# Handing w2 to the kernel already transposed, instead of transposing it on the chip

### What does this kernel compute?

```python
def attn(x, w1, w2, b2, mask):           # 4096 x 4096 weights
    a = einsum('ds,td->st', w1, w2) * mask
    return gelu(einsum('bds,st->bdt', x, a) + b2)
def ffn(x, qweight, scales, zeros, bias):
    w = (qweight * scales + zeros).reshape(O, I)
    return einsum('bsi,oi->bso', x, w) + bias
x = x + 0.5 * ffn(layernorm(x), ...)
x = x + attn(layernorm(x), ...)
x = x + 0.5 * ffn(layernorm(x), ...)
```

### Which lines change?

The w2 matrix comes in transposed (the host does it when it lays out the inputs), in f32. The stage that loads, transposes and stores w2 is gone. The slabs are loaded straight from the f32 input, cast on the way, by GpSimd's queue instead of SyncE's. In the second half, each mv load is one transfer instead of two halves with a semaphore each.

```diff
@@ gpsimd
-                    for r in range(32):
-                        if r >= 2:
-                            g.wait_ge(w2tr, 32 * (r - 1))
-                        g.dma_start(out=qt[:, (r % 2) * D:(r % 2) * D + D],
-                                    in_=w2[r * 128:(r + 1) * 128, :]
-                                    ).then_inc(a_ld[r % 2], 16)
...
-                    for k, (sb, tc, st, Sg) in enumerate(K_TILES):
+                    for qq, (sb, tc) in enumerate(P_PAIRS):
                         if sb not in done_sb:
...
-                        g.wait_ge(p1_ev, k + 1)
+                        if qq >= 2:
+                            g.wait_ge(p1_pe, K_BEFORE[qq - 1])
+                        sl2 = (qq % 2) * NC * 512
                         g.dma_start(
-                            out=amat[Sg * 128:(Sg + 1) * 128,
-                                     tc * 512:(tc + 1) * 512],
-                            in_=aev[:, (k % 2) * 512:(k % 2) * 512 + 512],
-                        ).then_inc(p1_st[k % 2], 16)
-                        if 4 <= k < 36:
-                            qw_load(k - 4)
+                            out=w2t[:, sl2:sl2 + NC * 512]
+                                .rearrange("p (c t) -> p c t", t=512),
+                            in_=w2T.rearrange("(c p) t -> p c t", p=128)
+                                [:, :, tc * 512:(tc + 1) * 512],
+                        ).then_inc(wt_ld[qq % 2], 16)
+                        for k in PAIR_TILES[qq]:
+                            Sg = K_TILES[k][3]
+                            g.wait_ge(p1_ev, k + 1)
+                            g.dma_start(
+                                out=amat[Sg * 128:(Sg + 1) * 128,
+                                         tc * 512:(tc + 1) * 512],
+                                in_=aev[:, (k % 2) * 512:(k % 2) * 512 + 512],
+                            ).then_inc(p1_st[k % 2], 16)
+                            if 4 <= k < 36:
+                                qw_load(k - 4)
@@ sync
                     for qq, (sb, tc) in enumerate(P_PAIRS):
-                        if qq >= 2:
-                            sync.wait_ge(p1_pe, K_BEFORE[qq - 1])
-                        sl2 = (qq % 2) * NC * 512
-                        sync.wait_ge(a_st[0], 256)
-                        sync.wait_ge(a_st[1], 256)
-                        sync.dma_start(
-                            out=w2t[:, sl2:sl2 + NC * 512]
-                                .rearrange("p (c t) -> p c t", t=512),
-                            in_=w2bT.rearrange("(c p) t -> p c t", p=128)
-                                [:, :, tc * 512:(tc + 1) * 512],
-                        ).then_inc(wt_ld[qq % 2], 16)
                         for k in PAIR_TILES[qq]:
@@ vector
-                    for r in range(32):
-                        for blk in range(NC):
...
-                            v.tensor_copy(
-                                asm[:, (r % 2) * D + blk * 128:
-                                    (r % 2) * D + blk * 128 + 128],
-                                ptr[b % 4][:],
-                            ).then_inc(w2ev, 1)
@@ scalar
-                        s.wait_ge(w2ev, 32 * (r + 1))
-                        s.dma_start(out=w2bT.rearrange("(c p) t -> p c t", p=128)
-                                    [:, :, r * 128:(r + 1) * 128],
-                                    in_=asm[:, (r % 2) * D:(r % 2) * D + D]
...
@@ tensor
-                            t.transpose(ptr[b % 4][:],
-                                        qt[:, (r % 2) * D + blk * 128:
-                                           (r % 2) * D + blk * 128 + 128],
-                                        ident_bf[:]).then_inc(w2tr, 1)
@@ second half, sync
                                     sync.dma_start(
-                                        out=mv[:, sl:sl + 16 * 512]
+                                        out=mv[:, sl:sl + NC * 512]
...
-                                    sync.dma_start(
-                                        out=mv[:, sl + 16 * 512:sl + NC * 512]
...
-                                    ).then_inc(mv_ldb[g % 2], 16)
@@ second half, tensor
-                                    if ii == half1:
-                                        t.wait_ge(mv_ldb[g % 2],
-                                                  mv_slot_done(u, p, oc))
@@ host
-    w2 = np.ascontiguousarray(np.asarray(L0_attn_w2, dtype=np.float32))
+    w2T = np.ascontiguousarray(np.asarray(L0_attn_w2, dtype=np.float32).T)
```

More of the change, by code:

```diff
@@ L105, in build_nc @@
     w1 = nc.dram_tensor("w1", [D, D], F32, kind="ExternalInput").ap()
-    w2 = nc.dram_tensor("w2", [D, D], F32, kind="ExternalInput").ap()
+    w2T = nc.dram_tensor("w2T", [D, D], F32, kind="ExternalInput").ap()
     mask = nc.dram_tensor("mask", [D, D], F32, kind="ExternalInput").ap()
@@ L114, in build_nc @@
     y_out = nc.dram_tensor("y_out", [TCORE, D], F32, kind="ExternalOutput").ap()
-    w2bT = nc.dram_tensor("w2bT", [D, D], BF16)
     amat = nc.dram_tensor("amat", [D, D], BF16)
@@ L140, in build_nc @@
     ms_ld = sem1("ms_ld")
[L141 to L144, removed]
+    id_ld = sem1("id_ld")
     wqtr = sem1("wqtr")
@@ L154, in build_nc @@
     mv_ld = semn("mv_ld", 2)
-    mv_ldb = semn("mv_ldb", 2)
     st_out = sem1("st_out")
[L157 to L160, removed]
     with es:
@@ L182, in build_nc @@
                 aev = es_1.enter_context(nc.sbuf_tensor("aev", [128, 2 * 512], BF16))
-                asm = w2t
                 pa = [es_1.enter_context(nc.psum_tensor(f"pa{i}", [128, 512], F32))
@@ L190, in _ @@
                 def _(g):
-                    g.dma_start(out=ident_bf[:], in_=ident_in[:, :]).then_inc(ms_ld, 16)
+                    g.dma_start(out=ident_bf[:], in_=ident_in[:, :]).then_inc(id_ld, 16)
                     w1v = w1.rearrange("(c p) s -> p c s", p=128)
@@ L215, in qw_load @@
                             g.wait_ge(ms, 4)
-                            g.wait_ge(w2tr, 1024)
                         if r >= 2:
@@ L271, in _ @@
                     v.memset(halves_bf[:], 0.5).then_inc(ms, 1)
-                    for r in range(32):
-                        for blk in range(NC):
[L274 to L277, removed]
-                            v.tensor_copy(
-                                asm[:, (r % 2) * D + blk * 128:
-                                    (r % 2) * D + blk * 128 + 128],
-                                ptr[b % 4][:],
-                            ).then_inc(w2ev, 1)
-                    v.wait_ge(ms_ld, 80)
+                    v.wait_ge(ms_ld, 64)
                     v.tensor_scalar_mul(scl_sb[:], scl_sb[:], 0.5).then_inc(ms, 1)
@@ L328, in _ @@
                     for r in range(32):
-                        s.wait_ge(w2ev, 32 * (r + 1))
-                        s.dma_start(out=w2bT.rearrange("(c p) t -> p c t", p=128)
-                                    [:, :, r * 128:(r + 1) * 128],
-                                    in_=asm[:, (r % 2) * D:(r % 2) * D + D]
-                                    .rearrange("p (c t) -> p c t", t=128)
-                                    ).then_inc(a_st[r % 2], 16)
-                    for r in range(32):
                         s.wait_ge(wqev, 32 * (r + 1))
@@ L344, in _ @@
                 def _(t):
[L345 to L351, removed]
-                            t.transpose(ptr[b % 4][:],
-                                        qt[:, (r % 2) * D + blk * 128:
-                                           (r % 2) * D + blk * 128 + 128],
-                                        ident_bf[:]).then_inc(w2tr, 1)
+                    t.wait_ge(id_ld, 16)
                     def wq_transpose_tile(r):
@@ L427, in _ @@
                                     S0, nk = ATT_SC[oc][0], len(ATT_SC[oc])
-                                    h1 = (nk + 1) // 2
-                                    amv = amat.rearrange("(c p) t -> p c t", p=128)
                                     sync.dma_start(
-                                        out=mv[:, sl:sl + h1 * 512]
+                                        out=mv[:, sl:sl + nk * 512]
                                             .rearrange("p (c t) -> p c t", t=512),
-                                        in_=amv[:, S0:S0 + h1,
-                                                oc * 512:(oc + 1) * 512],
+                                        in_=amat.rearrange("(c p) t -> p c t",
+                                                           p=128)
+                                            [:, S0:S0 + nk,
+                                             oc * 512:(oc + 1) * 512],
                                     ).then_inc(mv_ld[g % 2], 16)
-                                    sync.dma_start(
[L437 to L440, removed]
-                                    ).then_inc(mv_ldb[g % 2], 16)
                                 else:
@@ L445, in _ @@
                                         sync.wait_ge(q_st[1], 256)
```

(15 more changed lines are left out.)

### What did one profiled run look like?

One profiled execution on the slowest core, in us unless ns is written; L12 is line 12 of the kernel. 1 busy time (PEld: TensorE's weight loads), 2 busy tenths in 40 slices (PEclk: granted clock), 3 DMA queues, 4 the chain that ended last, 5 costly groups with the idle time before them and its releaser, 6 DMA issues.

```text
span 3319.3 us, 30854 instructions; the slowest of 8 cores (3255.0 to 3319.3 us)
## 1 busy us (share of the span) xinstructions
PE 2042.5 (62%) x9304; PEld 949.1 (29%) x9304; DVE 918.3 (28%) x4419; ACT 168.4 (5%) x157; POOL 83.6 (3%) x144
## 2 busy tenths in 40 slices
PE   1334344740766247655569986688944999567986
PEld 0122222320333123322233432233422334223432
DVE  1233331441666337620040014320003000423000
ACT  0000000000000000000030001200003000221000
POOL 0000000000000000000000000000000000000000
PEclk9999999865877567777868986789975989677988
DMA  9888886699799979895534321414344341141342
GB/s 139 140 143 138 146 144 143 168 176 170 109 190 185 189 119 136 168 218 122 179 96 152 102 72 36 133 51 142 112 143 161 103 151 61 36 135 59 103 134 120
DMA packets 506796, 433.41 MB, mean 131 GB/s; under 512 B 268432, under 2 KB 470960, under 8 KB 496400
## 3 DMA queue, kind: packets, MB, share of 16 engines
q1 hardware_dynamic: 214480, 255.34, 25.2%
q0 software_dynamic: 28992, 108.98, 22.0%
q10 hardware_dynamic: 263168, 67.11, 10.5%
HBM read 441.02 MB, written 91.10 MB: 160 GB/s over the span
## 4 chain that ended last, share of the span: by engine, by line
PE 49%; DMA 22%; another core or an unknown queue 11%; DVE 10%; issue 5%; ACT 2%; DVEq 1%; SPq 0%; ACTq 0%; POOLq 0%
PE ps L547 33%; DMA w2bT<-w2t 11%; PE pa L377 10%; DMA wdqT<-asm 7%; DVE x_sb L627 2%; DMA w2t<-w2bT 2%; DVE hT L613 2%; DVE asm L318 2%; PE ptr L362 2%; DVE h_tmp L602 2%; DMA x_sb<-x_in 2%; PE tr L523 2%; PE ps L557 1%; DVE w2t L278 1%
## 5 line engine op out<-in xcount | busy, mean ns | idle before, releaser
L547 PE MATMUL ps<-mv,hT 128*128 128x512 bf16 x4536 | 1095.9, 408 | 141.6 <-DVE x_sb L627 136.7
L547 PEld LDWEIGHTS ps<-mv,hT 128*128 128x128 bf16 x4536 | 467.1, 104 | 768.7 <-issue 307.6
L377 PE MATMUL pa<-w2t,w1blk 128*128 128x512 bf16 x1760 | 439.2, 415 | 307.5 <-DMA w1blk<-w 258.4
L352 PE MATMUL ptr<-ident_bf,qt 128*128 128x128 bf16 x1024 | 175.9, 266 | 356.1 <-DMA qt<-w 213.6
L627 DVE SCALAR_TENSOR_TENSOR x_sb<-ps,x_sb 128x512 f32<-128x512 f32 x128 | 80.8, 687 | 1003.5 <-PE ps L557 1003.5
L377 PEld LDWEIGHTS pa<-w2t,w1blk 128*128 128x128 bf16 x1760 | 182.6, 105 | 550.7 <-issue 381.5
L523 PE MATMUL tr<-ident_bf,h_tmp 128*128 128x128 bf16 x768 | 130.6, 266 | 254.9 <-DVE h_tmp L602 241.0
L362 PE MATMUL ptr<-ident_bf,wout 128*128 128x128 bf16 x1024 | 163.1, 238 | 192.6 <-DVE asm L318 182.6
L278 DVE COPY w2t<-ptr 128x128 bf16<-128x128 bf16 x1024 | 165.5, 218 | 365.4 <-DMA w2bT<-w2t 271.3
L293 DVE TENSOR_SCALAR wout<-qt,scl_sb,zro_sb 128x128 bf16<-128x128 bf16 x1024 | 231.2, 307 | 0.4 <-issue 0.3
L352 PEld LDWEIGHTS ptr<-ident_bf,qt 128*128 128x128 bf16 x1024 | 106.4, 104 | 425.4 <-issue 399.1
(11 more groups left out here) (34 smaller groups left out, 200.8 us busy)
## 6 DMA issues: line engine op xcount, KB each, us to landing
mv<-wdqT SPq DMA_DIRECT2D x64, 2048.0 KB, 13.9
w2t<-w2bT SPq DMA_DIRECT2D x14, 4096.0 KB, 45.2
w1blk<-w POOLq DMA_DIRECT2D x16, 2048.0 KB, 52.2
qt<-w POOLq DMA_DIRECT2D x32, 1024.0 KB, 15.2
w2bT<-w2t ACTq DMA_DIRECT2D x32, 1024.0 KB, 22.8
qt<-qw POOLq DMA_DIRECT2D x32, 1024.0 KB, 14.6
wdqT<-asm ACTq DMA_DIRECT2D x32, 1024.0 KB, 19.5
x_sb<-x_in SPq DMA_DIRECT2D x8, 2048.0 KB, 18.9
```

What stands on the lines that cost most here:

```text
L352: t.transpose(ptr[b % 4][:], qt[:, (r % 2) * D + blk * 128: (r % 2) * D + blk * 128 + 128], ident_bf[:]).then_inc(w2tr, 1)
L377: ins = t.matmul(pa[k % 2][:], w1blk[:, dc * 1024 + st * 128: dc * 1024 + st * 128 + 128], w2t[:, (qq % 2) * NC * 512 + dc * 512: (qq % 2) ...
L547: t.matmul(psb[j][:], hT[:, ic * 512 + j * 128: ic * 512 + j * 128 + 128], mv[:, sl + ii * 512:sl + ii * 512 + 512], start=(ii == 0), stop ...
```

### How fast was the old version?

| what | value |
|---|---|
| time, median of 2 | 3362.6 us (3305.68 and 3419.53) |
| profiled execution, its own time | 3320.8 us |
| its span, slowest core | 3319.3 us |
| spans of the 8 cores | 3255.0 to 3319.3 us |
| mean granted TensorE clock | 0.810 to 0.818 of full |
| PE, DVE, ACT, POOL busy | 62%, 28%, 5%, 3% |
| first pa matmul (L377) starts | 556.9 us |
| last pa matmul ends, about | 1626 us |

### What happened to the run time?

The kernel now needs 3.9% less time.

The changed kernel takes 3190.6 us (median of 11) against 3317.6 us (median of 10); the ratio after to before is 0.9605, with a 95% interval of 0.9558 to 0.9652. The profiled execution took 3175.3 us, against 3320.8 us before.

A forecast was written before the change was run, and what follows sets the result against it. It took the first 557 us to be paced by DMA transfers, with PE working 176 us. From 3320.8 us it took off 450 for the dropped stage and added 210 for serial slabs: 3080 us, range 2950 to 3210 us.

The forecast's parts named there:

- The saved stage: Start of the kernel: with the w2 stage dropped, the first pa matmul starts near 105 us, not 556.9; 450 us saved.
- The second half's weight loads (mv): Second half: PE never waits for mv loads, so merging their two halves gives about nothing.
- More DMA work: Middle stage: 14 slabs moved to the software queue add about 200 us of DMA time, where DMA was 0.82 busy.
- The added cost: Middle stage: slabs issued only after the previous slab's last tile is evicted, on the software queue; net 210 us added.
- Thirteen loads of 33 to 46 us: Middle stage: thirteen slab loads, each issued after the previous slab's last tile; 430 to 600 us before deductions.
- Slab waits: Deduction from the added cost: the 49.1 us that PE lost on slabs in all before the change goes away.
- Eight of the loads: Middle stage: eight slab loads start beside a tile's 32 transposes or a store wait and hide 10 to 20 us.
- Store waits: Middle stage: perhaps half of DVE's 145.7 us of waits for wdqT stores goes, draining while PE waits.
- My rival: 13 loads of 40 us wholly exposed, store waits stay: 471 us added, about 3340 us; within 2% 0.06, slower 0.02.

### Why was the prediction right in its direction and too low in its time?

**The main cause.** The kernel got faster because the stage that loaded, transposed and stored w2 is gone: the first tile matmul moved from 555.6 to 95.3 us (medians over 8 cores), 460 us. It got faster by only 4% because 334 us of that came back in the next stage, where each slab of w2 is now loaded only after the last tile of the pair before it, with nothing else for TensorE to do, and at twice the bytes read. Kernels with each combination of slab source and issue order give the middle stage (from the first tile matmul to the loads of x that open the second half, median over cores):

| slabs | issued ahead | issued after the pair before |
|---|---|---|
| bf16 from DRAM scratch | 1041.0 us (before) | 1181.5 us (SyncE), 1189.8 us (GpSimd) |
| f32 input, cast on load | 1159.5 us | 1374.8 us (after) |

Serial issue costs 140 us with bf16 slabs and 215 us with f32 slabs; f32 slabs cost 118 us when issued ahead and 193 us when serial (185 us against bf16 slabs serial on the same queue). The two are worth more together; a longer load costs most where nothing hides it. With issue ahead put back alone, everything else as in the changed kernel, it took 2970.3 us, and the same with the second half's weight loads split again 2972.4 us, 0.902 of the kernel before. So the order of issue alone stands between 0.96 and 0.90, and held back more than the change brought.

**The range and the sum.** 3190.6 us lies inside 2950 to 3210 us, 110 us above the 3080 us of the forecast and near the upper end. The 210 us of added cost do not follow from the terms given for it: the middle of 430 to 600 us, less 120 us hidden, 49 us of slab waits and 73 us of store waits, is 273 us. What was measured is 321 us, and two errors of opposite sign, below, partly cancel in it; so the right direction rests on the saved stage, and the nearness of the time in part on luck.

**The saved stage: right.** I had the first tile matmul near 105 us and 450 us saved; it was 95.9 us on the slowest core and 461 us. The first slab landed in 34.35 us, against my 33 us from the rate of the w1 loads.

**The second half's weight loads (mv): right.** I said that merging their halves gives about nothing, as no matmul of the second half waited for one. The second half took 1681.9 us before and 1685.0 us after; with prefetched slabs it took 1671.8 us with split loads and 1677.8 us with merged ones.

**More DMA work: right in size, 200 us forecast.** The stage's DMA work rose from 880 to 1060 us, 180 us. I put it down to the software queue. That was wrong: issued one at a time, bf16 slabs on that same queue landed in 24.7 us, 25.6 us on SyncE's, and the stages were 8 us apart. The Trainium skill says so in "DMA: Bandwidth & Descriptors", section "Issuing engines are not separate DMA queues": transfers from any engine run on the same 16 DMA engines. These two runs agree. What costs is the f32 source with its cast: 41.0 us a slab. The software queue had looked dear in the kernel before (730 us for 108.98 MB, against 836 us for 255.34 MB on the hardware queue) because it carried the casting loads; 58.7 MB of bf16 slabs added only 196 us to it.

**The added cost: the step that went wrong.** I forecast 210 us for the serial slabs; on the slowest cores it was 1394 - 1073 = 321 us. The terms, one by one:

- Thirteen loads of 33 to 46 us, 430 to 600 us in all. PE's idle time before tile matmuls, less what lay before the first, is 748 us, against 283 us before: 465 us more. The three slabs behind a w1 reload cost little (the pieces of the chain are 100.5, 95.9 and 84.6 us, 281 us, with a mean of 94, where the three w1 waits were 258.4 us), the ten others some 46 us each. Together with the 24 us of slab waits that went inside the stage, that is 489 us: within the term.
- Slab waits: I took off 49.1 us. 24.9 of them lay before the first tile matmul, in time that the saved stage had already counted, so this term was 25 us too large.
- Eight of the loads were to hide 10 to 20 us each beside a tile's transposes or a store wait. This fell. PE stood for 49.16 us before a typical one of them, longer than the 39.97 us of the load; the last two slabs, with no dequantization left around them, kept it only 32.9 and 32.6 us. The load is issued behind a qweight load that waits 12.28 us for VectorE, when PE has done its transposes. But that place in line is not the reason either: with the slabs issued ahead of that load, one slab went out 15.1 us sooner and PE started at 293.2 instead of 291.8 us, the slabs' median landing rose from 39.4 to 52.8 us (medians over cores), and the kernel took 3193.9 us. In the changed kernel the DMA engines were full (share 1.05) over those 16 us with a qweight load and the store of transposed weights. 80 to 160 us in my sum were worth nothing.
- Store waits: I took off half of VectorE's 145.7 us of waits for stores of transposed weights. Nearly all went (2.8 us left), and PE's idle time before its weight transposes fell from 192.6 to 50.0 us, 143 us. That term was too small by about 70 us and covers part of the other's fault. It goes with the serial slabs: in the kernel before with bf16 slabs issued one at a time, the same idle time was 47.2 us on core 0, for 144.6 us.

465 less 143 is 322 us, which is what was added. My rival, "loads of 40 us wholly exposed while the store waits stay, 471 us added, 3340 us", had the exposure right and the store waits wrong.

**What was not in the sum.** I reckoned the hidden part from PE's time beside a load, not from what the DMA engines had in hand in that time. The stage average of 0.82 had given no sign of it; by windows the changed kernel's share is 1.05 just before and during a slab wait and 0.36 in the tiles after it, so there was room for a slab under the tiles, where the prefetching kernel loads it, and none just before the wait.

### What carries over to other kernels?

When a stage is taken out and its transfers are handed to another engine's queue, look at where each issue now stands in that engine's program: a double buffer whose load is issued after the last use of the other half is a single buffer. Here issuing one pair ahead was worth 215 us, more than the 123 us that the change itself gained on the median core. Move the issue ahead of compute, not ahead of another load: a slab issued 15 us sooner, in a time when the DMA engines were full, gained nothing. The Trainium skill's "DMA: Bandwidth & Descriptors" (section "Rules for kernel authors") says to issue the DMA early and wait late; the runs agree, with that limit.

### What had not been expected of the hardware

- A load cast from f32 costs more than one of bf16 with the same destination: 41.0 us for a 4 MB bf16 slab that takes 24.7 us without the cast on the same queue. Why it is less than twice, with twice the bytes read, is not shown.
- The changed kernel's first slab is issued at 61.39 us. GpSimd stood for 51.13 us before it, right after issuing the w1 block and the small loads, though no semaphore wait stands there in its program. What held it was not looked into; a slab 0 that goes out ahead of those loads was not tried.
- TensorE's granted clock falls to 0.50 (its lower level, 1.2 GHz) while PE waits for a slab (251 to 291 us of the changed kernel), and the stage's mean is 0.68 instead of 0.73. It cost little: tile matmuls took 419 ns on average in the changed kernel and 415 ns before. The windows of the changed kernel, in and after a wait:

```profile
242.00:291.00 49.00, 0.53 (x3) 0.31 (x3) 7.99 (x38) 0.00 (x0) 2.22 (x2) 0.50 1.05 150
291.00:321.00 30.00, 26.07 (x125) 12.80 (x127) 18.39 (x96) 0.00 (x0) 1.64 (x3) 0.84 0.36 73
```

  The second row also shows the waste: 0.36 DMA share while PE has tiles to do, 1.05 while it has none.
- The mean clock of the whole kernel fell from about 0.815 to 0.754 in about equal parts because the removed stage ran at 1.00 and because the middle stage is longer and lower (0.68 for 0.73); the second half had 0.80 in both.
